# Slot softmax of a soft-MoE dispatch: shifted in token layout by maxima turned once per batch

### What does this kernel compute?

```python
logits = jnp.einsum('bmd,npd->bmnp', x, phi_n)
D = jax.nn.softmax(logits, axis=1)
C = jax.nn.softmax(logits.reshape(bsz, m, n * p), axis=-1)
Xs = jnp.einsum('bmd,bmnp->bnpd', x, D)
hdn = _layernorm(Xs, ln_g[:, None, :], ln_b[:, None, :])
hdn = jnp.einsum('bnpd,ndh->bnph', hdn, w1) + b1[:, None, :]
...
Y = jnp.einsum('bsd,bms->bmd', Ys, C)
```

### Which lines change?

The maximum over a slot's tokens is now taken in three parts: VectorE takes the elementwise maximum of the three token tiles of `L` (`mx`, 125 x 1024), TensorE turns that once (8 transposes), VectorE reduces it over the 125 columns of each block (`slm`, negated), and TensorE lays the result back over all rows, with 8 transposes of a broadcast column. VectorE adds that PSUM tile to each tile of `L` in place, ScalarE takes the exponential in place, and `L` itself is the weight of the slot inputs; `EDT`, `ED` and their transposes are gone. The sum of a slot's weights comes from a column of ones behind `q` (193 columns instead of 192). All small transposes (`q`, `EC`, slot inputs) share a ring of two PSUM banks, the slot inputs have two banks instead of four, `xs2` has two buffers, and the order on each engine is written out stage by stage: stage s has the logits of batch s, the slot weights and inputs of batch s-1, and the turned slot inputs of batch s-2.

```diff
--- before.py
+++ after.py
+    pL, pX, pM, pR = T["pairs"][0:2], ps[4:6], T["pairs"][2], ps[6:8]
+    PAIRS_B = SC // 2
+    q, qA, qB, L, EC, ECT, xs2, mx = (T[n] for n in ("q", "qA", "qB", "L", "EC", "ECT", "xs2", "mx"))
     HALVES = SLOTS // 512
     rows = lambda t: min(TOK, LEN - t * TOK)
+
+
+    def turned_in_order():
+
+        yield from (("q", 0, 0), ("q", 0, 1))
+        for s in range(B + 1):
+            b = s - 1
+            names = [("ect", b, c) for c in range(4)] + [("ht", b - 1, p) for p in range(3)] + [("ect", b, 4), ("ht", b - 1, 3)]
+            names += [("ect", b, 5), ("ect", b, 6), ("q", s + 1, 0), ("q", s + 1, 1), ("ect", b, 7)]
+            yield from (n for n in names if 0 <= n[1] and (n[0] != "q" or n[1] < B))
+        yield from (("ht", B - 1, p) for p in range(PAIRS_B))
+    number = {name: n for n, name in enumerate(turned_in_order())}
...
+            def bank_for(name):
+                n = number[name]
+                if n >= 2:
+                    pe.wait_ge(S["small_read"], n - 1)
+                return pR[n % 2]
...
+            def maxima_turned(b):
+                pe.wait_ge(S["tiles_max"], b + 1)
+                if b >= 1:
+                    pe.wait_ge(S["xs_read"], PAIRS_B * b)
+                for c in range(SC):
+                    mm = pe.transpose(pM[:, c * P:c * P + TOK], mx[0:TOK, c * P:(c + 1) * P], T["ident"][0:TOK, 0:TOK])
+                mm.then_inc(S["mx_turned"], 1)
+
+            def maxima_over_rows(b):
+                pe.wait_ge(S["slot_max"], b + 1)
+                for c in range(SC):
+                    mm = pe.transpose(pM[0:TOK, c * P:(c + 1) * P], bcast(T["slm"][:, c], TOK), T["ident"][:, :])
+                mm.then_inc(S["shift_ready"], 1)
...
-            def slot_weights_turned(k):
-
-                pe.wait_ge(S["edt_ready"], k + 1)
-                if k >= 1:
-                    pe.wait_ge(S["ed_read"], k)
-                for t in range(TPB):
-                    mm = pe.transpose(pE[0:rows(t), t * P:(t + 1) * P], EDT[:, k % 3, t * TOK:t * TOK + rows(t)],
-                                      T["ident"][:, :])
-                mm.then_inc(S["ed_turned"], 1)
...
             def slot_inputs(b, p):
                 if p == 0:
-                    pe.wait_ge(S["ed_read"], SC * (b + 1))
+                    pe.wait_ge(S["ed_ready"], TPB * (b + 1))
+                    if b == 0:
+                        pe.wait_ge(S["ones_ready"], 1)
+                else:
+                    if p >= 2:
+                        pe.wait_ge(S["xs_read"], PAIRS_B * b + p - 1)
                 for cc in range(2):
                     c = 2 * p + cc
                     for t in range(TPB):
-                        mm = pe.matmul(pX[p][:, cc * D:(cc + 1) * D], ED[0:rows(t), b % 2, t, c * P:(c + 1) * P],
+                        mm = pe.matmul(pX[p % 2][:, cc * (D + 1):(cc + 1) * (D + 1)], L[0:rows(t), b % 2, t, c * P:(c + 1) * P],
                                        q[0:rows(t), b % 3, t, :], start=(t == 0), stop=(t == TPB - 1))
                 mm.then_inc(S["xs_done"], 1)
...
+            for s in range(B + 1):
+                b = s - 1
+                if s < B:
+                    logits(s, 0, 0)
+                if b >= 0:
+                    maxima_over_rows(b)
+                if s < B:
+                    logits(s, 0, 1)
+                if b >= 0:
+                    token_weights_turned(b, 0)
+                if s < B:
+                    logits(s, 1, 0)
+                if b >= 0:
+                    token_weights_turned(b, 1)
+                if s < B:
+                    logits(s, 1, 1)
+                if b >= 0:
+                    token_weights_turned(b, 2)
+                if s < B:
+                    logits(s, 2, 0)
+                if b >= 0:
+                    token_weights_turned(b, 3)
+                    slot_inputs(b, 0)
+                if b >= 1:
+                    slot_inputs_turned(b - 1, 0)
+                if s < B:
+                    logits(s, 2, 1)
+                if b >= 1:
+                    slot_inputs_turned(b - 1, 1)
+                if b >= 0:
+                    slot_inputs(b, 1)
+                if b >= 1:
+                    slot_inputs_turned(b - 1, 2)
+                if b >= 0:
+                    token_weights_turned(b, 4)
+                    slot_inputs(b, 2)
+                if b >= 1:
+                    slot_inputs_turned(b - 1, 3)
+                if b >= 0:
+                    token_weights_turned(b, 5)
+                    slot_inputs(b, 3)
+                    token_weights_turned(b, 6)
+                if s + 1 < B:
+                    turn(s + 1)
+                if b >= 0:
+                    token_weights_turned(b, 7)
+                if s < B:
+                    maxima_turned(s)
+            for p in range(PAIRS_B):
+                slot_inputs_turned(B - 1, p)
...
-                act.activation(EC[0:TOK, b % 2, t, :], pL[t % 2][0:TOK, :], ACT.Exp, bias=T["lgm"][0:TOK, k % 2:k % 2 + 1],
-                               accum_out=T["zc"][0:TOK, k:k + 1])
-                act.activation(L[0:TOK, b % 2, t, :], pL[t % 2][0:TOK, :], ACT.Copy).then_inc(S["lg_read"], 1)
+                    act.wait_ge(S["xs_done"], PAIRS_B * (b - 1))
+                    act.wait_ge(S["small_done"], number["ect", b - 2, SC - 1] + 1)
+                act.activation(L[0:TOK, b % 2, t, :], pL[k % 2][0:TOK, :], ACT.Copy).then_inc(S["lg_copied"], 1)
+                act.activation(EC[0:TOK, b % 2, t, :], pL[k % 2][0:TOK, :], ACT.Exp, bias=T["lgm"][0:TOK, k % 2:k % 2 + 1],
+                               accum_out=T["zc"][0:TOK, k:k + 1]).then_inc(S["lg_read"], 1)
+
+            def slot_weights(b, t):
+                act.wait_ge(S["shifted"], TPB * b + t + 1)
+                w = L[0:rows(t), b % 2, t, :]
+                act.activation(w, w, ACT.Exp).then_inc(S["ed_ready"], 1)
...
-                if k < STEPS:
-                    act.wait_ge(S["lt_max"], k + 1)
-                    if k >= 3:
-                        act.wait_ge(S["ed_turned"], k - 2)
-                    act.activation(EDT[:, k % 3, 0:LEN], pT[:, 0:LEN], ACT.Exp, bias=T["ltm"][:, k % 2:k % 2 + 1],
-                                   accum_out=T["zd"][:, k:k + 1]).then_inc(S["edt_ready"], 1)
-                    act.wait_ge(S["ect_turned"], k + 1)
-                    half, place = c // (SC // 2), c % (SC // 2)
-                    if place == 0 and b >= 1:
-                        act.wait_ge(S[f"ect_stored{half}"], 16 * b)
-                    act.activation(ECT[:, half, place, :], pC[:, 0:SEQ], ACT.Copy).then_inc(S["ect_read"], 1)
...
+                b = s - 1
+                if b >= 0:
+                    slot_weights(b, 0)
+                    copy_token_weights(b, 0)
+                if s < B:
+                    read_logits(s, 0)
+                if b >= 0:
+                    copy_token_weights(b, 1)
+                    slot_weights(b, 1)
+                    copy_token_weights(b, 2)
+                    slot_weights(b, 2)
+                if s < B:
+                    read_logits(s, 1)
+                if b >= 0:
+                    copy_token_weights(b, 3)
+                    read_slot_inputs(b, 0)
+                if b >= 1:
+                    copy_slot_inputs(b - 1, 0)
+                    copy_slot_inputs(b - 1, 1)
+                if s < B:
+                    read_logits(s, 2)
+                if b >= 0:
+                    read_slot_inputs(b, 1)
+                if b >= 1:
+                    copy_slot_inputs(b - 1, 2)
+                if b >= 0:
+                    copy_token_weights(b, 4)
+                    read_slot_inputs(b, 2)
+                if b >= 1:
+                    copy_slot_inputs(b - 1, 3)
+                if b >= 0:
+                    copy_token_weights(b, 5)
+                    read_slot_inputs(b, 3)
+                    copy_token_weights(b, 6)
+                if s + 1 < B:
+                    copy_q(s + 1)
+                if b >= 0:
+                    copy_token_weights(b, 7)
...
+            def max_of_two(b):
+                dve.wait_ge(S["lg_copied"], TPB * b + 2)
+                if b >= 1:
+                    dve.wait_ge(S["mx_turned"], b)
+                dve.tensor_tensor(mx[0:TOK, :], L[0:TOK, b % 2, 0, :], L[0:TOK, b % 2, 1, :], ALU.max)\
+                    .then_inc(S["two_max"], 1)
+
+            def max_of_three(b):
+                n = rows(TPB - 1)
+                dve.wait_ge(S["lg_copied"], TPB * b + TPB)
+                dve.wait_ge(S["two_max"], b + 1)
+                dve.tensor_tensor(mx[0:n, :], mx[0:n, :], L[0:n, b % 2, TPB - 1, :], ALU.max).then_inc(S["tiles_max"], 1)
+
+            def slot_max(b):
+                dve.wait_ge(S["mx_turned"], b + 1)
+                dve.tensor_reduce(T["slm"][:, :], pM[:, :].rearrange("s (c n) -> s c n", n=P)[:, :, 0:TOK], AX.X, ALU.max,
+                                  negate=True).then_inc(S["slot_max"], 1)
+
```

(211 more changed lines are left out.)

51 lines of the change are left out of this document (14 added, 37 removed).

### What did one profiled run look like?

One profiled execution on the slowest core, in us unless ns is written; L12 is line 12 of the kernel. 1 busy time (PEld: TensorE's weight loads), 2 busy tenths in 40 slices (PEclk: granted clock), 3 DMA queues, 4 the chain that ended last, 5 costly groups with the idle time before them and its releaser, 6 DMA issues. The chain is left out here.

```text
span 2399.9 us, 41759 instructions
## 1 busy us (share of the span) xinstructions
PE 2174.9 (91%) x14659; PEld 1945.7 (81%) x14659; DVE 1358.0 (57%) x3616; ACT 1133.1 (47%) x2203; POOL 861.3 (36%) x760
## 2 busy tenths in 40 slices
PE   2999999999999999999999995978697889969988
PEld 1888999999999998999999884977465566759988
DVE  4676667667667667667667652422486365542222
ACT  1655565655655565555555541322343465542320
POOL 4444555555555554554555531101330000000000
PEclk9999999999999999999999996999798799989989
DMA  5700000000000000000000202666000010119966
GB/s 160 238 4 4 4 4 4 6 7 4 8 6 4 7 6 4 9 6 4 9 4 1 65 1 73 188 166 176 20 20 0 26 52 39 52 41 329 331 202 222
DMA packets 102376, 150.39 MB, mean 63 GB/s; under 512 B 14724, under 2 KB 80174, under 8 KB 101548
## 3 DMA queue, kind: packets, MB, share of 16 engines
q1 hardware_dynamic: 78636, 118.36, 15.7%
q10 hardware_dynamic: 17984, 20.30, 2.6%
q0 software_dynamic: 5568, 9.27, 1.3%
HBM read 102.32 MB, written 45.50 MB: 62 GB/s over the span
## 5 line engine op out<-in xcount | busy, mean ns | idle before, releaser
L303 PE MATMUL banks<-t_wt,t_l 128*128 128x256 f32 (+1 forms) x2836 | 597.5, 350 | 0.0
L483 POOL TENSOR_TENSOR t_rstd<-t_var,t_minus_half 128x4 f32<-128x4 f32 (+1 forms) x379 | 367.1, 968 | 633.4 <-DVE t_var L412 632.0
L303 PEld LDWEIGHTS banks<-t_wt,t_l 128*128 128x128 f32 x2836 | 510.3, 192 | 51.9
L366 ACT ACTIVATE t_sq<-banks 128x512 f32<-128x512 f32 (+1 forms) x379 | 215.9, 570 | 560.4 <-PE banks L303 558.0
L420 DVE TENSOR_TENSOR t_yn<-banks,t_rstd 128x512 f32<-128x512 f32 (+1 forms) x379 | 249.0, 657 | 367.8 <-POOL t_rstd L483 366.7
L294 PE MATMUL banks<-t_wt,t_l 128*128 128x128 f32 x2836 | 385.7, 278 | 4.1 <-ACT t_l L384 2.9
L294 PEld LDWEIGHTS banks<-t_wt,t_l 128*128 128x128 f32 x2836 | 355.2, 193 | 13.8 <-ACT t_l L384 3.9
L489 POOL TENSOR_TENSOR t_zrstd<-t_zvar,t_minus_half 128x8 f32<-128x8 f32 x188 | 307.6, 1637 | 25.3 <-DVE t_zvar L447 25.3
L400 ACT ACTIVATE t_l<-banks,t_cols 128x512 f32<-128x512 f32 x376 | 286.4, 777 | 43.2 <-PE banks L356 39.7
L384 ACT ACTIVATE t_l<-banks,t_cols 128x512 f32<-128x512 f32 (+1 forms) x381 | 284.8, 747 | 13.6 <-PE banks L316 8.3
L409 DVE TENSOR_REDUCE t_ss<-t_sq 128x4 f32<-128x512 f32 (+1 forms) x379 | 244.6, 645 | 80.9 <-ACT t_sq L366 74.0
(11 more groups left out here) (330 smaller groups left out, 3581.1 us busy)
## 6 DMA issues: line engine op xcount, KB each, us to landing
t_w<-in_w SPq DMA_DIRECT2D x64, 480.0 KB
t_w<-in_w SPq DMA_DIRECT2D x27, 576.0 KB, 5.1
ect<-t_ECT SPq DMA_DIRECT2D x16, 750.0 KB, 3.2
t_l<-in_w1a SPq DMA_DIRECT2D x27, 384.0 KB, 5.4
sorted_by_expert<-t_h SPq DMA_DIRECT2D x4, 2400.0 KB, 11.1
routed_by_expert<-t_h SPq DMA_DIRECT2D x4, 2400.0 KB, 17.7
t_ectb<-ect ACTq DMA_DIRECT2D x5, 1500.0 KB, 8.0
t_w1x<-in_w1x SPq DMA_DIRECT2D x64, 97.5 KB
```

Of the source, the lines that this page charges most:

```text
L303: mm = pe.matmul(psY[bank][:, t * C:end * C], src[:, at:at + P], weights[:, C:(1 + end - t) * C], start=False, stop=(t + 1 == n))
L366: act.activation(T["sq"][:, par, 0:n], psY[bank][:, 0:n], ACT.Square).then_inc(S["squared"], 1)
L483: pool.tensor_tensor(T["rstd"][:, par, 0:n], T["var"][:, par, 0:n], T["minus_half"][:, 0:n], ALU.pow)\
```

### What were the times without the change?

| what | value |
|---|---|
| time, median of 3 runs | 2409.25 us (2405.05 to 2409.69) |
| the profiled execution's own time, and its span | 2401.78 us, 2399.9 us |
| mean granted TensorE clock | 0.963 of full speed |
| whole span: PE / DVE / ACT / POOL busy | 91% / 57% / 47% / 36% |
| 1958 to 2124 us, within dispatch: PE / DVE / ACT busy | 148.65 / 96.23 / 95.99 us of 166 |
| granted clock in 1868-1958, 1958-2124, 2124-2147 us | 0.90, 0.98, 0.85 |

### What was expected?

The prediction took TensorE to bound dispatch, the rest of its time being a three-engine loop. It took 40 us over eight batches plus 8 us for the first and last off 2409, giving 2361 us, range 2340 to 2392.

### Did it help?

The kernel now needs 2.9% less time.

The changed kernel takes 2338.09 us (median of 4 runs, 2331.04 to 2341.75) against 2408.06 us before (median of 4, 2405.05 to 2409.69), a ratio of 0.9707 with a 95% interval of 0.9678 to 0.9737.

A forecast was written before the change was run, and what follows sets the result against it.

The forecast's parts named there:

- TensorE bounds dispatch, and the rest of its time is a loop: Dispatch before: TensorE busy 148.65 of 166 us; otherwise the next turn waits for VectorE's maximum and ScalarE's exponential.
- 3.5 us of TensorE's work per batch: Dispatch: 48 of a batch's transposes go and 16 come, 32 x 0.11 = 3.5 us less TensorE work.
- 5 us less per batch: Each dispatch batch was to fall from 31.6 to 26 to 27 us, 40 us over eight batches.
- The rate of 31.6 us before: Time per dispatch batch in the kernel before, read as (2146.9 - 1925.9) / 7.
- the new chain and the ring: Per batch in dispatch, 1 to 2 us of the new chain and the two-bank ring were expected to show.
- 8 us more for the first and the last batch: First and last dispatch batch, where the eight loops had little to hide behind: some 8 us more gain.
- the 48 us forecast: Whole gain expected, all in dispatch: 40 us over eight batches plus 8 us for the first and last.
- The laying of logits over the chain: In each batch, four logit products and four turns of EC, about 8 us of TensorE, were to cover the chain.
- the strongest way to a slower kernel: Dispatch chain uncovered, with ring waits and lower clock: 40 us per batch, kernel near 2470 us; slower given 0.04.
- the sum for faster: Dispatch: 5 us less per batch, 40 us over eight, plus 8 us at first and last: 48 us off 2409.

### Why the prediction had the direction and missed the size

**The main cause.** Before, TensorE was held up in every batch, and its clock fell with it; the change takes nearly all of these waits away, and only then does its smaller work show. With TensorE's 32 removed transposes per batch put back into the changed kernel it took 2361.9 us, against 2406.5 for the kernel before (median of 17 runs beside the variants) and 2338.1 for the changed one: 44.6 of the 68 us do not come from TensorE's work, 23.9 do. With the same transposes left out of the kernel before, its waits kept, it took 2410.9 us: the smaller work is worth nothing alone. TensorE's idle time in a full batch fell from 3.1 to 0.3 us, and the batch from 33.0 to 25.5 us.

The waits were of two kinds. Each of a batch's eight slot blocks went through a loop (turn the logits, maximum on VectorE, exponential on ScalarE, and only then the next turn into the one PSUM bank); these loops held TensorE up for 6.9 us in five full batches. The turned slot inputs had a single bank as well, which ScalarE emptied late, behind its reads of the next batch's logits; that was 9.0 us. The loops' part is shown by a run: with 0.38 us taken off VectorE's maximum, TensorE's work untouched, the kernel took 2397.2 us instead of 2406.5, the loops' waits fell to 2.5 us, and the other wait stayed at 9.0. The change ends both at once, with one chain per batch in place of eight loops, a ring of two banks for the small transposes, and another order on every engine. No run takes only one of these away, so how the 44.6 us divide between them is open.

**TensorE bounds dispatch, and the rest of its time is a loop: right in part.** That the loop's length is on the path is shown by the run with the shorter maximum. That the loop is all of the rest was wrong: it is 6.9 of 15.9 us of waits in five full batches. The step read for it started 2.19 us after the one before, but not for nine transposes alone: four transposes of slot inputs stand between them (1969.15 to 1969.77 us), and TensorE was idle for 0.58 us. The Trainium skill, in "Perfetto Trace Analysis", section "Optimization Strategy", says that the same gap, repeated on the engine that should be saturated, can mean too little SBUF or PSUM for the next tile, such as too few buffers. The trace before is in line with it: both gaps are waits for a single bank, 1.8 us once per batch for the turned slot inputs and 4.3 us in five batches for the turned logits. A second bank alone was not tried.

**3.5 us of TensorE's work per batch: right.** Putting the transposes back cost 3.3 us per full batch and 23.9 us in all.

**5 us less per batch: the step that failed, mis-sized by 2.5 us.** A full batch went from 33.0 to 25.5 us, 7.5 us less. The prediction's 5 us hold 3.5 for the transposes, so 1.5 for everything else; measured, everything else is 4.2 us, from 33.0 us before to 28.8 with the transposes put back. Of these 4.2 us, 3.2 are idle time (3.4 us per batch before, as the mean of six, and 0.2 with the transposes put back), and 1.0 is that the same number of instructions kept TensorE busy for 28.6 instead of 29.6 us, with no gaps and at full clock. Two readings made it small. The rate of 31.6 us before was the mean of seven intervals, of which the seventh has no logits to make and lasts 23.0 us; the six full ones last 33.0. And the new chain and the ring were to show with 1 to 2 us per batch, where they show with 0.3. Over six full batches the forecast had 30 us and the traces 45.1.

**8 us more for the first and the last batch: nearer.** These 8 us come on top of 5 us for each of the two, 18 us in all. Measured are 18.7 us up to the first batch's statistics, 0.2 us in the last interval and 3.5 us after it, 22.4 us. So of the 19.5 us by which dispatch's gain of 67.5 us exceeds the 48 us forecast, 15.1 lie in the full batches and 4.4 here.

Before, the first slot inputs started 51.9 us after the start of dispatch (1859.6 to 1911.5 us), after all eight loops of the first batch and two of the second, with the second's logits between them; now it is 35.2 us (1866.5 to 1901.7 us). Of the 18.7 us only 2.9 are idle time (9.8 us before, 6.9 after). The rest is busy time: 224 matmul records lie ahead of the first statistics before and 157 after, and more of them ran at the lower clock. Three variants bear on it. With the transposes put back the stretch took 50.6 us, so 15.7 of the 18.7 us stay; it held 181 records, because the new order brings the first statistics forward, and the last interval holds more (132 instead of 97) without being longer (21.6 instead of 23.0 us). With the shorter maximum in the kernel before it took 62.3 instead of 66.3 us. With the chain uncovered it took 46.5 us, so the cover is not what made it short.

The last interval gained 0.2 us: it has no logits as cover, and the chain stands open there, with 1.6 us of waiting ahead of the laying back and 1.6 ahead of the slot inputs.

**The laying of logits over the chain: right.** Slot inputs start 9.0 us after the laying back (1941.87 to 1950.91 us; 8 were forecast), and TensorE works nearly all that time. Without that cover, with the same operations, a batch took 39.6 us and the kernel 2436 us. That is the case which the prediction named as the strongest way to a slower kernel, at 40 us per batch; it did not come because the order covers the chain. That 40 and 39.6 agree so closely is partly luck: the forecast had 29 us of work at the lower clock and 11 us of waits, the run 31.5 us busy and 8.1 us idle.

**The clock was left out of the sum for faster.** In dispatch, gaps cost twice: once as gaps, and again where the granted clock falls behind them. The first batch was granted 0.81 before and 0.88 after, and the full batches 0.95 to 1.00 before and 1.00 after. A batch at 0.95 took 33.8 us where one at 1.00 took 32.8. With TensorE's two levels, 1.2 and 2.4 GHz, the stretch at the lower level in the first batch is (1 - 0.81) x 2 x 66.3 = 25 us before and (1 - 0.88) x 2 x 47.6 = 11 us after; were TensorE busy in all of it, half of the difference, 7 us, would be the clock's share of the 18.7, as an estimate. The Trainium skill, in "Perfetto Trace Analysis", section "Matmul Optimizations", says that the matmul engine scales its power with its utilization, so that matmuls should run back to back in batches. The runs agree broadly: full batches were granted 1.00 with TensorE idle 0.3 us per batch, 0.95 to 1.00 with 3 to 5 us in the kernel before, 0.90 with 4.7 us and 0.82 with 8.1 us in the two slower variants. The idle time alone does not settle it, as 5 us went with 1.00 in one batch.

### What carries over to other kernels?

Where a chain of three engines returns to TensorE once per block, first take away the return, as here by one reduction for all blocks, and then count TensorE's instructions: the same 32 transposes were worth 24 us without the waits and nothing with them. Do not stop at the first loop that explains a wait: list all of TensorE's waits in a stretch by what they wait for. Here the largest, 9.0 of 15.9 us, was for a single bank that ScalarE emptied behind longer work. Lay the next item's independent matmuls over the remaining chain, and check each engine's order for it; the same operations in a plain order were 98 us slower. When a rate is read from first and last occurrences, take the intervals of the fill and of the drain (the first and the last items) out, and price them by themselves.

### What did the runs show of the hardware that was not expected?

Removing TensorE work made a kernel slower. With 32 of a batch's transposes left out of the kernel before and its waits kept, it took 2410.9 us instead of 2406.5 (ratio 1.0007 to 1.0039). The granted clock of a full batch went from 0.95 or 1.00 to 0.90, 24 matmul records of the slot inputs took 5.86 us instead of 4.18, and the batch took 34.1 us instead of 32.8 to 33.8. The reverse shows in the last interval of the changed kernel: with the transposes put back it was granted 1.00 instead of 0.85 and took 21.6 us (2088.6 to 2110.2 us) instead of 22.8, although it had more to do.
